# Five products for each projection, patches issued first, identity products in the fill

### Which function is being tuned?

```python
h = concat([cls, patchify(x) @ W + b, txt])          # (64, 274, 192)
n = layernorm(h)
q, k, v = heads(n @ Wq + bq), heads(n @ Wk + bk), heads(n @ Wv + bv)
s = q @ k.T / sqrt(16)
u = v_ = 0
for _ in range(3):                                    # per head, in logs
    u = log_mu - logsumexp(s + v_, over columns)
    v_ = log_mu - logsumexp(s + u, over rows)
ctx = (exp(s + u + v_) * 274) @ v
h = h + layernorm(ctx @ Wo + bo + n)
m = layernorm(h)
out = h + gelu(m @ W0.T + b0) @ W1.T + b1             # W0, W1 scaled by mixed coefficients
```

### Which lines change?

The 192 features are cut in 128 and 64. The low part of the last 64 features is put on partitions 64 to 127 under their high part, and the high weights of these features are stored twice, so that one matmul over 128 rows does high x high and high x low of them: five matmuls for each projection. The load queue issues the patches of image 0 first, then the weights of the back part, then the text; the feed-forward weights come after the patches of image 1. TensorE gets identity products (`spare`) at nine places from its start up to the start of image 0's PLAN pass (71 in all), into columns of a bank that nobody reads. The order of calls and the numbers of the banks are new on all engines over the whole kernel; ScalarE's table loads move with them. GpSimd has three more small instructions for the coefficients of the new layout.

```diff
-HALF = E // 2
+LAST = E - P
+HALF_ROWS = (P, LAST)
-PRODUCTS = tuple((w, t, half) for w, t in ((0, 0), (1, 0), (0, 1)) for half in range(2))
+PRODUCTS = ((0, 0, 0, P), (0, 0, 1, P), (0, 1, 2, P), (1, 0, 0, P), (1, 1, 2, E - P))
-        wqk_part = [sb(f"wqk_{i}", [HALF, 2, BLOCKS, P], F32R) for i in ("high", "low")]
+        wqk_part = [sb(f"wqk_{i}", [P, 2, BLOCKS, P], F32R) for i in ("high", "low")]
-        hnT_part = [sb(f"hnT_{i}", [HALF, 2, S], F32R) for i in ("high", "low")]
+        hnT = sb("hnT", [P, 3, S], F32R)
...
                 bank = take(job, n, r, "N_0", "N_1")
-                for i, (w, t, half) in enumerate(PRODUCTS):
-                    last = nc.tensor.matmul(bank[:, 0:S], wqk_part[w][:, half, b, :],
-                                            hnT_part[t][:, half, :],
+                for i, (w, slot, t, rows) in enumerate(PRODUCTS):
+                    last = nc.tensor.matmul(bank[:, 0:S], wqk_part[w][0:rows, slot, b, :],
+                                            hnT[0:rows, t, :],
                                             start=(i == 0), stop=(i == len(PRODUCTS) - 1))
...
+            def spare(n, r):
+                if banks.uses[r] > 0:
+                    pe.wait_ge(bank_free[r], banks.uses[r])
+                for i in range(n):
+                    nc.tensor.matmul(psum[r][:, SPARE:SPARE + P], ident[:], ident[:], start=True, stop=True)
+
+            pe.wait_ge(pool_prep, POOL_FIRST)
+            spare(22, 0)
             embed(0, 0, 0)
             embed(0, 1, 1)
+            spare(13, 2)
             turn_hn(0, 0, 2)
             turn_hn(0, 1, 3)
-            embed(1, 0, 4)
-            project(0, 0, 5)
-            embed(1, 1, 6)
-            project(0, 1, 7)
-            values(0, 2, 0)
-            values(0, 0, 1)
-            project(0, 2, 2)
-            values(0, 1, 3)
-            embed(2, 0, 4)
+            spare(3, 4)
+            project(0, 0, 4)
+            project(0, 1, 5)
+            project(0, 2, 6)
+            values(0, 2, 7)
+            embed(1, 0, 0)
+            values(0, 0, 1)
+            values(0, 1, 2)
+            embed(1, 1, 3)
+            spare(13, 4)
...
-            load_txt(0)
             load_x(0)
+            load_back_weights()
+            load_txt(0)
             load_x(1)
+            load_ffn_weights()
             load_txt(1)
-            load_x(2)
             stack_block(0, 0)
             stack_block(0, 1)
+            load_x(2)
             load_txt(2)
...
-            def split_low(job, image, half, high, low, ready):
+            def split_low(job, image, half, tokens, ready):
                 dve.wait_ge(*full(job, image))
                 bank = held(job, image)
                 dve.wait_ge(ready, 2 * image + half + 1)
-                nc.vector.tensor_tensor(low, bank[0:HALF, 0:S], high.bitcast(F32), ALU.subtract)\
+                if half == 0:
+                    nc.vector.tensor_tensor(tokens[:, 1, :], bank[:, 0:S], tokens[:, 0, :].bitcast(F32),
+                                            ALU.subtract).then_inc(freed(job, image), 1)
+                    return
+                nc.vector.tensor_tensor(tokens[LAST:P, 2, :], bank[0:LAST, 0:S],
+                                        tokens[0:LAST, 2, :].bitcast(F32), ALU.subtract)\
                     .then_inc(freed(job, image), 1)
...
     def halves(w):
-        return w.reshape(2, HALF, -1).transpose(1, 0, 2)
+        first, last = w[0:P], w[P:E]
+        return np.stack([first, np.concatenate([last, last], axis=0)], axis=1)
```

More of the change, by code:

```diff
@@ L579, in values @@
                 if t < 2:
-                    for i, (w, part, half) in enumerate(PRODUCTS):
-                        last = nc.tensor.matmul(bank[:, 0:E], hnT_part[part][:, half, P * t:P * t + P],
-                                                wv_part[w][:, half, :],
+                    for i, (w, slot, part, rows) in enumerate(PRODUCTS):
+                        last = nc.tensor.matmul(bank[:, 0:E], hnT[0:rows, part, P * t:P * t + P],
+                                                wv_part[w][0:rows, slot, :],
@@ L583, in values @@
                                                 start=(i == 0), stop=(i == len(PRODUCTS) - 1))
                     return done(job, n, last)
-                for side in range(2):
+                for side, rows in enumerate(HALF_ROWS):
                     for j in range(4):
                         last = nc.tensor.matmul(bank[32 * j:32 * j + 32, 0:GROUPS * D],
-                                                hnT_rest[:, side, :], wv_by_place[:, side, :, j, :],
+                                                hnT_rest[0:rows, side, :],
+                                                wv_by_place[0:rows, side, :, j, :],
@@ new lines, in _ @@
+            spare(13, 4)
+            turn_hn(1, 0, 4)
+            spare(3, 5)
+            scores(0, FIRST, 0, 5, 1, 2, 0)
+            turn_hn(1, 1, 6)
+            scores(0, FIRST, 4, 3, 4, 7, 5)
+            project(1, 0, 1)
+            project(1, 1, 6)
+            scores(0, FIRST, 8, 2, 0, 3, 4, 1, 7, 5, 2, 0, 3, 4, 1, 7, 6)
+            embed(2, 0, 5)
+            scores(0, FIRST, 22, 2, 0, 3, 4)
+            project(1, 2, 1)
+            scores(0, FIRST, 26, 7)
+            embed(2, 1, 6)
@@ new lines, in _ @@
+            spare(6, 5)
+            turn_logs("L", 0, 0, 5)
+            spare(7, 2)
+            scores(1, FIRST, 0, 2, 0)
+            spare(3, 3)
+            scores(0, COLUMNS, 0, 3, 4, 7, 6, 5)
+            values(1, 1, 1)
+            values(1, 2, 2)
+            scores(0, COLUMNS, 5, 0, 3, 4, 7)
+            values(1, 0, 6)
+            scores(0, COLUMNS, 9, 5)
+            scores(1, FIRST, 2, 0)
+            scores(0, COLUMNS, 10, 6, 3, 4)
+            scores(1, FIRST, 3, 1)
+            scores(0, COLUMNS, 13, 7, 5)
@@ L630, in _ @@
+            scores(1, FIRST, 4, 6)
+            scores(0, COLUMNS, 15, 3, 4, 7, 5, 3, 4, 2)
+            scores(1, FIRST, 5, 7)
+            scores(0, COLUMNS, 22, 5, 3, 4, 2, 5)
+            turn_hn(2, 0, 3)
+            scores(1, FIRST, 6, 4)
             embed(3, 0, 2)
[L631 to L634, removed]
+            scores(1, FIRST, 7, 5)
+            turn_logs("M", 0, 1, 0)
+            turn_hn(2, 1, 1)
@@ L648, in _ @@
[L648 to L651, removed]
+            spare(1, 2)
+            scores(0, PLAN, 0, 2, 6, 7)
+            project(2, 0, 4)
+            scores(0, PLAN, 3, 1, 5)
+            scores(1, FIRST, 9, 3)
+            scores(0, PLAN, 5, 2, 6, 7)
+            project(2, 1, 1)
+            scores(0, PLAN, 8, 4, 5, 2, 0, 6, 7)
+            project(2, 2, 4)
+            scores(0, PLAN, 14, 1, 5, 2, 0, 6, 7, 1, 4)
@@ L707, in _ @@
[L707 to L713, removed]
+            scores(1, COLUMNS, 0, 7, 1, 5)
+            h6(0, 2)
+            scores(1, COLUMNS, 3, 0, 7, 1, 4)
+            t6(0, 6)
+            scores(1, COLUMNS, 7, 2, 5, 0)
+            scores(2, FIRST, 5, 7)
+            scores(1, COLUMNS, 10, 3)
@@ new lines, in _ @@
+            context(0, 0, 1)
+            scores(1, COLUMNS, 11, 6, 4, 2, 5, 7, 0, 3, 1)
+            context(0, 1, 6)
+            scores(1, COLUMNS, 19, 4, 2, 5)
+            scores(2, FIRST, 6, 7)
+            scores(1, COLUMNS, 22, 0)
+            out_proj(0, 0, 6)
+            scores(1, COLUMNS, 23, 3, 1)
+            out_proj(0, 1, 4)
+            scores(1, COLUMNS, 25, 2, 5)
+            out_proj(0, 2, 6)
+            turn_hn(3, 0, 4)
+            scores(2, FIRST, 7, 0)
+            embed(4, 0, 3)
@@ new lines, in _ @@
+            scores(2, FIRST, 8, 1)
+            turn_logs("M", 1, 1, 6)
+            turn_hn(3, 1, 2)
+            scores(2, FIRST, 9, 5)
+            embed(4, 1, 7)
+            scores(1, PLAN, 0, 0, 6, 4, 3, 1, 5, 0, 6)
+            project(3, 0, 2)
+            scores(1, PLAN, 8, 4, 3, 1)
+            scores(2, FIRST, 10, 5)
+            scores(1, PLAN, 11, 0, 6, 4)
+            project(3, 1, 7)
+            scores(1, PLAN, 14, 3)
+            project(3, 2, 1)
+            scores(1, PLAN, 15, 2, 0)
@@ L714, in _ @@
+            scores(2, FIRST, 11, 6)
+            scores(1, PLAN, 17, 4, 3, 2)
+            values(3, 0, 0)
+            scores(1, PLAN, 20, 4)
+            turn_h2(0, 0, 7)
+            scores(1, PLAN, 21, 3, 2, 4)
+            h4(1, 0, 0)
+            scores(1, PLAN, 24, 5, 3)
+            scores(2, FIRST, 12, 2, 1)
+            scores(1, PLAN, 26, 4)
+            h4(1, 1)
+            scores(2, FIRST, 14, 7, 5)
             turn_h2(0, 1, 3)
-            scores(2, FIRST, 13, 0)
-            h4(1, 1)
@@ new lines, in _ @@
+            t6(1, 3)
+            scores(2, COLUMNS, 6, 1, 5, 6)
+            scores(3, FIRST, 4, 2)
+            ffn_down(0, 0, 4)
+            scores(2, COLUMNS, 9, 7, 0)
+            scores(3, FIRST, 5, 1)
+            context(1, 0, 5)
+            scores(2, COLUMNS, 11, 3, 6, 2, 4, 1, 5)
+            context(1, 1, 7)
+            scores(2, COLUMNS, 17, 0)
```

(297 more changed lines are left out.)

1475 lines of the change are left out of this document (594 added, 881 removed).

### Where does the old version spend its time?

One profiled execution on the slowest core, in us unless ns is written; L12 is line 12 of the kernel. 1 busy time (PEld: TensorE's weight loads), 2 busy tenths in 40 slices (PEclk: granted clock), 3 DMA queues, 4 the chain that ended last, 5 costly groups with the idle time before them and its releaser, 6 DMA issues.

```text
span 551.7 us, 13516 instructions; the slowest of 8 cores (543.8 to 551.7 us)
## 1 busy us (share of the span) xinstructions
PE 469.1 (85%) x4800; PEld 297.6 (54%) x4800; DVE 363.1 (66%) x1262; ACT 374.1 (68%) x1465; POOL 130.9 (24%) x208
## 2 busy tenths in 40 slices
PE   0168659989799989999999999899998899868895
PEld 0157424634465547565756676566555455543475
DVE  5035678678688666868985898489957854861150
ACT  1000559785769965979799889687999778854221
POOL 4026259783013400312040212101500200020020
PEclk9989655989899998999999999899999979978999
DMA  4515122021303120123022101210120000000100
GB/s 86 182 45 126 44 67 55 9 60 33 87 2 91 33 58 3 34 66 92 9 84 59 51 18 39 61 38 18 42 66 27 19 2 26 10 18 1 33 14 19
DMA packets 34141, 25.21 MB, mean 46 GB/s; under 512 B 6481, under 2 KB 32346, under 8 KB 34074
## 3 DMA queue, kind: packets, MB, share of 16 engines
q1 hardware_dynamic: 31786, 22.84, 15.1%
q10 hardware_dynamic: 2288, 1.50, 1.3%
HBM read 10.57 MB, written 2.81 MB: 24 GB/s over the span
## 4 chain that ended last, share of the span: by engine, by line
PE 50%; DVE 16%; ACT 12%; DMA 8%; SPq 5%; issue 4%; POOL 3%; DVEq 0%; POOLq 0%; ACTq 0%
PE bank L368 8%; PE bank L348 8%; PE bank L544 5%; PE bank L509 5%; PE bank L381 4%; PE bank L531 4%; ACT G L1611 4%; PE bank L464 4%; PE bank L486 3%; DMA a_spread<-a_rows_dram 3%; ACT PL L1611 2%; SPq L306 2%; ACT bank L1611 2%; DVE neg_r L1987 2%; DMA tok_w_sb<-in_tok_w 2%
## 5 line engine op out<-in xcount | busy, mean ns | idle before, releaser
L1611 ACT ACTIVATE bank<-bank,neg_r 128x274 f32<-128x274 f32 x216 | 100.5, 471 | 39.5 <-DVE neg_r L1987 38.8
L1611 ACT ACTIVATE G<-bank,neg_c 128x274 f32<-128x274 f32 x216 | 102.9, 497 | 20.3 <-DVE neg_c L1987 17.9
L1987 DVE TENSOR_REDUCE neg_c<-bank 128x1 f32<-128x274 f32 x216 | 83.7, 435 | 27.9 <-PE bank L348 25.9
L1987 DVE TENSOR_REDUCE neg_r<-bank 128x1 f32<-128x274 f32 x216 | 85.3, 433 | 20.9 <-PE bank L348 19.7
L1611 ACT ACTIVATE PL<-bank 128x274 f32<-128x274 f32 x216 | 82.9, 444 | 14.0 <-PE bank L348 13.1
L348 PE MATMUL bank<-k_stack,q_stack 96*128 96x274 bf16 (+1 forms) x384 | 82.7, 303 | 9.6 <-DMA k_stack<-log_rest 4.4
L544 PE MATMUL bank<-tok_w_sb,x_sb 128*128 128x192 f32 (+1 forms) x192 | 41.4, 376 | 28.2 <-DMA tok_w_sb<-in_tok_w 25.5
L1467 POOL TENSOR_TENSOR rstd_b<-mv_b,minus_half 128x3 f32<-128x3 f32 x8 | 7.3, 914 | 218.8 <-DVE mv_b L2138 218.8
L348 PEld LDWEIGHTS bank<-k_stack,q_stack 96*128 96x128 bf16 (+1 forms) x384 | 32.1, 101 | 44.3 <-issue 14.2
L1611 ACT ACTIVATION_READ_ACCUMULATOR PL<-bank 128x1 f32 x216 | 54.8, 254 | 0.0
L544 PEld LDWEIGHTS bank<-tok_w_sb,x_sb 128*128 128x128 f32 (+1 forms) x192 | 34.6, 196 | 32.4 <-DMA tok_w_sb<-in_tok_w 25.5
(11 more groups left out here) (184 smaller groups left out, 908.9 us busy)
## 6 DMA issues: line engine op xcount, KB each, us to landing
x_sb<-in_x SPq DMA_DIRECT2D x7, 588.0 KB, 5.2
q_stack<-qk_parts SPq DMA_DIRECT2D x48, 72.0 KB, 2.7
k_stack<-qk_parts SPq DMA_DIRECT2D x42, 72.0 KB, 3.2
a_spread<-a_rows_dram SPq DMA_DIRECT2D x32, 68.5 KB
q_stack<-qk_parts SPq DMA_DIRECT2D x48, 36.0 KB, 2.1
out_tokens<-out_sb SPq DMA_DIRECT2D x8, 192.0 KB
k_stack<-qk_parts SPq DMA_DIRECT2D x42, 36.0 KB, 2.1
a_rows_dram<-a_row SPq DMA_DIRECT2D x8, 137.0 KB, 2.3
```

The source lines that it names most:

```text
L1611: nc.scalar.activation(dst, bank[:, 0:S], ACT.Exp, accum_out=total[:, col:col + 1], **bias).then_inc(freed(job, image), 1)
L1987: nc.vector.tensor_reduce((neg_r, neg_c)[phase][:, col:col + 1], tile[:, 0:S], op=ALU.max, axis=AX_X, negate=True).then_inc(max_ready[phas ...
```

### How fast was the old version?

| | |
|---|---|
| median of three runs | 551.39 us |
| profiled execution: time, span of the slowest core | 553.44 us, 551.7 us |
| spans of the 8 cores | 543.8 to 551.7 us |
| TensorE matmul busy | 469.1 us (85%), 4800 instructions |
| ScalarE busy | 374.1 us (68%) |
| VectorE busy | 363.1 us (66%) |
| GpSimd busy | 130.9 us (24%) |
| granted TensorE clock, mean of the slowest core | 0.921 |
| chain that ended last | PE 50%, DVE 16%, ACT 12%, DMA 8% |

### What did the forecast say?

TensorE was taken to bound the full part, and loads, then a chain through one image, the fill. Sum: 551.4 - 12 (loads) - 3 (embedding) - 4 (clock) - 11 (products) + 2 (order) = 523 us, between 512 and 538.

### Faster or slower?

Slower: a run takes 1.9% more time than it did.

The changed kernel takes 562.88 us (median; 562.16 us the fastest) against 551.76 us before: a ratio of 1.0191, 95% interval 1.0152 to 1.0230, so slower by 1.9%.

What follows compares the result with a forecast made beforehand.

Steps and rivals of the forecast that it cites:

- One in six fewer is 19.5 us of TensorE: Projections: one product in six fewer saves 19.5 us of TensorE, of which 11 us were counted.
- Patches issued first, 12 us: Fill: loads issued near 1 us land the weights near 13 us instead of 25.47, taking 12 us off the chain.
- 3 us for the later embedding of image 1: Fill: embedding of image 1, 3.83 us on the chain, goes behind the first projection, saving 3 us.
- Clock in the fill, 4 us from the identity products: Fill: identity products fill TensorE's idle time and may keep the higher clock; only 4 us saved was counted.
- The new order of calls, 2 us lost: Each change of image and the end: the order can lose or win a few microseconds; 2 us lost was counted.
- The way to the other side: Full part: lower clock for 60 us costs up to 58 us, giving 581 us; chance of slower 0.04.

### Why was the prediction wrong?

The prediction was 523 us, faster by 5%; the kernel came out at 562.88 us against 551.76, slower by 1.9%.

The main cause is the fifth product of each projection, which uses 64 rows of TensorE's array. In the traces a 128-row product ahead of a 64-row one takes 214 ns and the 64-row one 319 ns, start to start, where one ahead of another 128-row one takes 128; so a projection takes 384 + 214 + 319 = 917 ns with five products against 6 x 128 = 768 ns with six. With nothing changed but the fifth product's rows, 128 for 64 (the added rows multiply low parts by low parts), the changed kernel took 537.79 us, 25.1 us less, and was faster than before by 2.4%. Of these, 14.1 us are there in the old order of calls too (558.52 against 544.43 us); the other 11 come only together with the new order, which has a price of its own, told below.

Step by step (the first log rows are the rows of the first log sums of an image, a landmark that all traces have):

- "One in six fewer is 19.5 us of TensorE", of which 11 us were counted. This is the step that failed, in its sign: five products took longer than six, as the fifth and its neighbour are not as short as the rest. With this part alone, in the old order, the kernel took 558.52 us, 7.3 us slower than before. The step also had a fault of size: it took a sixth of the busy time, 63.9 us for 288 products or 222 ns each, while the starts inside a group lie 128 ns apart. By starts one product fewer in 88 projections is 88 x 128 ns = 11.3 us (a little less, as 16 of them have 192 columns and not 274). With 128 rows in the old order, TensorE's busy time fell by 10.9 us and the time by 6.8 us, to 544.43 us. So 11 us was too much even for five good products.
- Patches issued first, 12 us, and 3 us for the later embedding of image 1. Right in kind and near in size. The first embedding product started 16.1 us earlier (9.4 for 25.5, where 13 was forecast), and the second half of the weights landed at 12.7 us; but then the chain waited for the text, which had been put behind weights and landed at 19.6 us. The forecast had no term for that wait. The start of the transposes came 13.4 us earlier (mean of the cores), and the first log rows of image 0 15.1 us; without the identity products, 12.1 us.
- Clock in the fill, 4 us from the identity products. Borne out: time at the lower clock up to the second image's log rows went from 51.6 to 39.3 us, and without the identity products the kernel took 566.69 us, 3.8 us more by the medians, whose intervals overlap, and 5.7 us more by the mean over the cores. It is a part of the 15.1 us, so the sum of loads, embedding and clock was to be 19 us and was 15.
- The new order of calls, 2 us lost. This term was far too small. The last stretch became 11.2 us longer, since up and down products of image 6 (those of the two halves of the feed-forward part) had been moved ahead of the gap that they used to fill, the wait for the last two layer norms of image 7; TensorE stood still, fell to the lower clock, and did the last 30 products in 10.47 us, where 36 had taken 4.89. With those products back in the gap, this stretch was 8.0 us shorter; with the fifth product over 128 rows and the order left alone, it was 8.8 us shorter. Both are needed for the loss of 11: either one gone, most of it goes. Behind the first log rows (means of the cores) the new order takes 472.2 us and the old one 464.2, with 128 rows in both: 8.0 us. With 64 rows in both it is 495.0 against 474.4 us: 20.6 us. Some of it is work that the new order only moved behind this landmark, such as the embedding of image 1, which had stood 3.83 us on the chain ahead of the first projection. The order's price with the six products was not measured.
- The way to the other side was named as the lower clock in the full part. The lower clock didn't spread in the full part: 32.0 us after and 32.8 before, from the second image's log rows to the last store of `a_rows` (the weights that each image sends through DRAM before its context). This part lost 12.8 us. It holds 65 of the 88 projections, which at 149 ns more each make 9.7 us of TensorE; with 128 rows it was 1.6 us shorter than before. In the old order the 64-row products made it only 3 us longer, so the new order has its share in the 12.8 us.

What remains open is why the lower clock at the end lasts so much longer with 64-row products. TensorE stands still for the same 5.4 us ahead of the last transposes in both kernels, on all eight cores, and falls to the lower clock in both. With 64 rows it then stays there for 17.1 us on seven cores and 20.5 on the eighth, with 128 rows for 6.8 us on all eight; only the rows of the fifth products differ. The traces show this; no run took it apart.

### What carries over to other kernels?

Count what a matmul costs from start to start in the trace, and look at the neighbours of one whose rows differ: fewer products are only cheaper if they all use the array in the same way, and among 128-row products, one padded to 128 rows can be far cheaper than one cut to the 64 rows that it needs (here 277 ns less for each projection). When work is moved forward out of a wait near the end, see what is left to do in that wait; here it kept the clock up too. A lead in the fill says nothing of the end: compare landmarks along the whole span.

### What did the runs show of the hardware?

- A 274-column product over 64 rows between 128-row ones: 319 ns to the next start, and 214 ns for the one ahead of it, against 127 to 130 ns for neighbours over 96 or 128 rows. With 192 columns, 285 and 202 ns against 112 to 114. Products over 96 rows take the same as those over 128, next to their like.
- The cost shows at the lower clock too: 524 ns and 362 ns against 228 ns.
- After the same 5.4 us of standing still near the end, the lower clock lasted 17.1 us or more with the 64-row products in the work that followed and 6.8 us with 128-row ones, on every core.
- The profile's length of such a product (387 ns at the higher clock) is under the cost, since it leaves out what its neighbour loses; its busy time says 67.6 against 63.9 us for the feed-forward products, where starts give 917 against 768 ns for each. The Trainium skill (Perfetto Trace Analysis, "Tensor Engine Instruction (MATMUL, LD_WEIGHTS)") has the end of a matmul as a reckoned time, not a measured one; that the spans overlap here (290 ns long, 128 ns apart) is in keeping with it, and does not prove it.
- 71 identity products became 142 records, 112 ns apart at the higher clock, and cut the time at the lower clock in the fill from 62.7 to 39.3 us.
